# Moving softmax scaling from VectorE to ScalarE in a four-layer cross-attention kernel

### What is the reference?

```python
def _L0_xattn_ref(hidden_states, encoder_hidden_states, ...):   # L1 and L3 alike
    q = hidden_states @ Wq            # (B, 112, 1024)
    k = encoder_hidden_states @ Wk    # (B, 375, 1024)
    v = encoder_hidden_states @ Wv
    ...
    logits = jnp.einsum('bhqd,bhkd->bhqk', q, k) * scale
    logits = logits + col_bias[None, None, :, :]
    probs = jax.nn.softmax(logits, axis=-1)
    out = jnp.einsum('bhqk,bhkd->bhqd', probs, v)
    out = out.transpose(0, 2, 1, 3).reshape(B, HW, HEADS * HEAD_DIM)
    return out @ Wo + bo + residual

def _L2_xattn_ref(x, cond, wq, wk, wv, wo, norm_w):
    xn = rmsnorm(x, norm_w)
    ...
    attn = jax.nn.softmax(scores.astype(jnp.float32), axis=-1)
    out = jnp.einsum('bgrts,bsgd->btgrd', attn, v).reshape(B, T, N_HEADS * HEAD_DIM)
    return residual + out @ wo
```

### What does the change do?

A table now names the engine that scales each head of a pair, for each layer. In the first layer ScalarE scales both heads instead of VectorE. In the second and the small layer ScalarE scales the first head instead of VectorE, and GpSimd scales the second as before. The last layer keeps VectorE. ScalarE's scaling follows the pair's two exponentials at once, in place in `probs`, and waits for each head's reciprocal; TensorE's transposes wait for the engine in the table.

```diff
-POOL_NORM = (0, 1, 1, 0)
+NORM = (("act", "act"), ("act", "pool"), ("act", "pool"), ("dve", "dve"))

-def pool_heads(n):
-    return sum(POOL_NORM[i // PAIRS] for i in range(n))
+def normed(engine, n, e):
+    return sum(NORM[i // PAIRS][j] == engine for i in range(n + 1) for j in range(2) if (i, j) <= (n, e))

             def transpose(n):
                 for e in range(2):
-                    if e == 1 and POOL_NORM[n // PAIRS]:
-                        pe.wait_ge(sems["pool_norm"], pool_heads(n + 1))
-                    else:
-                        pe.wait_ge(sems["dve_norm"], 2 * n - pool_heads(n) + e + 1)
+                    engine = NORM[n // PAIRS][e]
+                    pe.wait_ge(sems[f"{engine}_norm"], normed(engine, n, e))

+            def scale_probs(n):          # ScalarE
+                for e in range(2):
+                    if NORM[n // PAIRS][e] == "act":
+                        act.wait_ge(sems["dve_inv"], 2 * n + e + 1)
+                        copy(probs[:, n % HELD, e, :], probs[:, n % HELD, e, :], row_inv[:, n % HELD, e:e + 1]).then_inc(sems["act_norm"], 1)

                 if scored is not None:
                     exp(scored)
+                    scale_probs(scored)
                     scored = None

             def normalise(n):            # VectorE
                 ...
-                    if e == 0 or not POOL_NORM[n // PAIRS]:
+                    if NORM[n // PAIRS][e] == "dve":
                         dve.wait_ge(sems["dve_inv"], 2 * n + e + 1)
                         nc.vector.tensor_scalar(probs[...], probs[...], row_inv[...], None, ALU.mult).then_inc(sems["dve_norm"], 1)
```

More of the change, by code:

```diff
@@ L250, in program @@
             pe_p pe_s pe_t pe_pv pe_wo
-            act_ctx act_wk act_wv act_wk2 act_p act_exp act_t act_o act_root
+            act_ctx act_wk act_wv act_wk2 act_p act_exp act_norm act_t act_o act_root
             dve_ctx dve_p dve_wv dve_max dve_inv dve_norm dve_t dve_o dve_acc dve_step dve_table dve_ms dve_xn
@@ L892, in _ @@
                     scored = None
-                if step[0] == "scores" and POOL_NORM[step[1] // PAIRS]:
+                if step[0] == "scores" and "pool" in NORM[step[1] // PAIRS]:
                     scored = step[1]
```

### What did one profiled run look like?

One profiled execution on the slowest core, in us unless ns is written; L12 is line 12 of the kernel. 1 busy time (PEld: TensorE's weight loads), 2 busy tenths in 40 slices (PEclk: granted clock), 3 DMA queues, 4 the chain that ended last, 5 costly groups with the idle time before them and its releaser, 6 DMA issues.

```text
span 228.2 us, 4435 instructions; the slowest of 8 cores (226.6 to 228.2 us)
## 1 busy us (share of the span) xinstructions
PE 217.3 (95%) x1542; PEld 193.8 (85%) x1542; DVE 157.0 (69%) x460; ACT 128.2 (56%) x336; POOL 83.7 (37%) x117
## 2 busy tenths in 40 slices
PE   5499999999999999999999999999999899999994
PEld 5358999899988999899988898888987799888892
DVE  0455578975798545858669874588988258778981
ACT  2144478655667433578557457279676327455650
POOL 1032726952376040229957360026862600000000
DMA  5899879972202571003632203000000000000000
GB/s 117 253 326 294 269 206 288 319 285 96 92 10 85 207 264 80 4 0 95 177 100 95 92 0 95 1 0 3 0 0 1 3 0 4 0 0 3 0 3 20
DMA packets 8293, 22.18 MB, mean 97 GB/s; under 512 B 880, under 2 KB 3808, under 8 KB 7888
## 3 DMA queue, kind: packets, MB, share of 16 engines
q1 hardware_dynamic: 8272, 21.90, 30.8%
HBM read 21.78 MB, written 0.11 MB: 96 GB/s over the span
## 4 chain that ended last, share of the span: by engine, by line
PE 87%; DVE 4%; DMA 3%; issue 2%; ACT 2%; SPq 1%; POOL 1%; DVEq 0%; ACTq 0%
PE bank L359 53%; PE bank L478 10%; PE bank L463 7%; PE bank L520 5%; PE bank L402 4%; DMA wk_raw<-in_wk 3%; PE bank L369 3%; PE bank L495 2%; PE bank L456 1%; DVE pT_lo L663 1%; PE bank L427 1%; POOL probs L860 1%; ACT pT_hi L542 1%; ACT probs L585 1%; ACT v_hi L542 1%
## 5 line engine op out<-in xcount | busy, mean ns | idle before, releaser
L839 POOL TENSOR_TENSOR wv_lo<-wv_raw,wv_hi 128x256 fp32r<-128x256 f32 (+1 forms) x46 | 34.3, 778 | 31.6 <-ACT wv_hi L542 31.6
L359 PE MATMUL bank<-wv_hi,ctxT_hi 128*125 128x256 f32 (+1 forms) x144 | 43.3, 301 | 0.1
L839 POOL TENSOR_TENSOR wk_lo<-wk_raw,wk_hi 128x256 fp32r<-128x256 f32 (+1 forms) x45 | 33.6, 776 | 24.1 <-ACT wk_hi L542 24.1
L359 PE MATMUL bank<-wv_hi,ctxT_lo 128*125 128x256 f32 (+1 forms) x144 | 40.8, 283 | 0.0
L359 PE MATMUL bank<-wv_lo,ctxT_hi 128*125 128x256 f32 (+1 forms) x144 | 40.7, 283 | 0.0
L585 ACT ACTIVATE probs<-probs,neg_max 112x375 f32<-112x375 f32 x64 | 38.2, 605 | 0.0
L542 ACT ACTIVATE pT_hi<-bank 125x336 fp32r<-125x336 f32 x64 | 25.5, 446 | 16.3 <-PE bank L478 16.2
L359 PE MATMUL bank<-ctxT_hi,wk_hi 128*128 128x376 f32 x92 | 32.6, 355 | 0.0
L663 DVE TENSOR_TENSOR pT_lo<-bank,pT_hi 125x336 fp32r<-125x336 f32 x64 | 29.6, 502 | 3.7 <-ACT pT_hi L542 3.5
L359 PE MATMUL bank<-ctxT_lo,wk_hi 128*128 128x376 f32 x92 | 30.8, 335 | 0.0
L359 PE MATMUL bank<-ctxT_hi,wk_lo 128*128 128x376 f32 x92 | 30.7, 333 | 0.0
(11 more groups left out here) (95 smaller groups left out, 443.3 us busy)
## 6 DMA issues: line engine op xcount, KB each, us to landing
wv_raw<-in_wv SPq DMA_DIRECT2D x11, 512.0 KB, 5.2
wk_raw<-in_wk SPq DMA_DIRECT2D x11, 512.0 KB, 4.7
wo<-in_wo SPq DMA_DIRECT2D x3, 1024.0 KB, 13.9
x_wq<-in_wq SPq DMA_DIRECT2D x2, 1024.0 KB, 9.5
wk_raw<-in_wk SPq DMA_DIRECT2D x3, 256.0 KB, 7.7
x_wq<-in_wq SPq DMA_DIRECT2D x1, 768.0 KB, 11.2
ctx_raw<-in_ctxT SPq DMA_DIRECT2D x2, 376.0 KB, 6.0
wv_raw<-in_wv_wide SPq DMA_DIRECT2D x1, 640.0 KB, 5.1
```

Source lines behind the costliest of these rows:

```text
L359: last = nc.tensor.matmul(dst, lhs(a, c), rhs(b, c), start=(i == 0), stop=(i == total - 1))
L839: return nc.gpsimd.tensor_tensor(dst, raw, hi.bitcast(F32), ALU.subtract)
```

### How fast was the old version?

| what | value |
|---|---|
| time, median of 3 | 230.29 us (230.22 to 230.86) |
| the profiled execution: its time, its span | 230.1 us, 228.2 us |
| spans of the 8 cores | 226.6 to 228.2 us |
| busy: TensorE, VectorE | 217.3 us (95%), 157.0 us (69%) |
| busy: ScalarE, GpSimd | 128.2 us (56%), 83.7 us (37%) |
| chain that ended last: TensorE, VectorE, ScalarE, GpSimd | 87%, 4%, 2%, 1% |

### What was expected?

TensorE was taken to bound the first two layers and be not quite full in the small one. About 0.5 us added against up to 0.4 us saved gave +0.1 us: 230.4 us, between 229.4 and 231.9.

### Did it help?

New time over old: 1.0055, so slower.

| what | before | after |
|---|---|---|
| time, median of 7 | 230.58 us | 231.81 us |
| ratio, with its 95% interval | | 1.0055 [1.004, 1.0069] |
| spans of the 8 cores | 226.6 to 228.2 us | 227.5 to 230.0 us |
| busy: TensorE, VectorE | 217.3, 157.0 us | 219.3, 139.9 us |
| busy: ScalarE, GpSimd | 128.2, 83.7 us | 142.9, 82.8 us |

The change made the kernel 1.23 us slower. To find where, the profiled execution of each kernel is cut at seven starts on TensorE: the first and the last transpose of `probs`, the transposes of x ahead of the second, the small and the last layer (the turn of x), and the small layer's first and last scores. The table has the median over the 8 cores; the 4.3 us from the small layer's turn of x to its first scores are left out, as they are the same in both. TensorE runs the same list of work in both kernels, so the stretches can be set side by side.

A forecast was written before the change was run, and what follows sets the result against it.

The forecast's parts named there:

- The first layer is worth 0: First layer: ScalarE gets about 1 us more per pair, rising from 64% to about 80%; TensorE should not notice; worth 0.
- The second layer was counted with the first: First two layers: TensorE bounds the kernel, busy 20.00 of 20 us in the second, with room on VectorE and ScalarE.
- The transposes wait for GpSimd's longer scaling: Small layer: GpSimd scales the second head in 811 ns and transposes wait for it, so ScalarE's 483 ns is hidden.
- The new copy stands before pT_hi at the small layer's end: Small layer's end: the chain runs through pT_hi, then pT_lo; the copy ahead adds about 0.5 us once.
- VectorE drops a scaling in the next pair: Small layer's end: VectorE makes one scaling less in the next pair, worth up to 0.4 us.
- ScalarE was put at 21.8 us: Small layer: eight copies bring ScalarE from 17.9 to about 21.8 of 25 us.
- The copy was sized at 483 ns: ScalarE's 32 new 112x375 copies, priced by the nearest row, a 128x376 copy of 483 ns: 15.5 us more there.
- The way to a slower kernel that the forecast named: Small layer's first pair and last three: late copies delay pT_hi or high parts, 4 x 0.5 us, 232.3 us; slower 0.33.

### Why the prediction's likeliest case was 1.4 us too low

The main cause of the slower time: ScalarE works its list in order, and in the second and the small layer the new copy (the scaling of one head, 0.5 us) stands ahead of pT_hi, the high part of a pair's transposed probabilities, and of the weights' high parts, for which VectorE, GpSimd and in the end TensorE wait. With the 16 copies of those two layers alone the kernel lost 1.6 us (1.1 to 2.2). With all 32 copies, but the 7 that stood ahead of pT_hi of the pair before put behind it, it lost 0.3 us (0 to 0.6).

The forecast was 230.4 us, no change to speak of, at most 231.9; measured were 231.81 us against 230.58. Of the miss, 0.3 us is the kernel before: the forecast started from 230.29 us, the median of 3 executions, and the median of 7 is 230.58. The other 1.1 us is the change itself, put at +0.1 and measured at +1.23. The time lies 0.09 us inside the stated range, and that is luck: two losses of about 0.5 us each had been put at nothing.

- The first layer is worth 0, since ScalarE rises only to 80% and TensorE works ahead: right. That layer took 49.8 us before and after, ScalarE reached 19.46 of 25 us, and with the first layer's copies alone the ratio was 1.000 [0.999, 1.001].
- The second layer was counted with the first as bound by TensorE with room beside it, and no loss was put there: wrong, and the first step that failed. It lost 0.45 us. A window from the middle of it, with TensorE at 20.00 of 20 us and ScalarE at about 11, says nothing of the layer's last pairs, which lie outside it. There two projection pieces stand between a pair's scores and the next transposes, so ScalarE takes exponentials and scaling ahead of pT_hi of the pair before. pT_lo, the low part that VectorE makes from pT_hi, and with it the next transposes, come about 0.3 us later; the rest, about 0.2 us, was lost at one earlier pair, in a wait for GpSimd's scaling. With those 7 copies put behind pT_hi the layer took 59.9 us, against 60.05 before the change.
- The transposes wait for GpSimd's longer scaling, so the copy beside it is hidden: this holds for the head and misses what stands behind the copy, the second step that failed. TensorE hardly waited for ScalarE's scaled heads (0.2 us, once). But the copies of three pairs made wk_hi, ScalarE's high part of the next key weights, about 0.7 us later (10.7 us behind the small layer's first scores, 10.0 before). GpSimd's splits of 5.6 us, which make the low parts of the key and value weights, began that much later, and its scaling of the fourth pair stood behind them: TensorE waited 0.5 us more. With VectorE scaling as before, and 32 copies that no other engine waits for added at the same places, the picture was the same (+1.95 us, of it 0.7 us of waiting at that fourth pair). With GpSimd's scaling put between the splits, on top of the 7 copies moved, that wait was gone, and the kernel took 231.64 us against 232.05 for the kernel before on the same chip. GpSimd's order alone was not tried on the kernel before, which lost about 0.3 us at that place too.
- The new copy stands before pT_hi at the small layer's end and adds about 0.5 us once: right in place and size. TensorE waited 0.53 us for pT_lo there, where it had not waited before.
- VectorE drops a scaling in the next pair, worth up to 0.4 us: the mechanism was right and the size half of it. VectorE's scaling no longer stood between the pair's two reciprocals, so GpSimd's scaling of the second head began 0.28 us behind the exponential and not 0.49, and about 0.2 us came back. With the added copies, where VectorE kept its scalings, it was 0.50 us again and nothing came back. The stretch lost 0.4 us net, where the sum had +0.1.
- In a stretch of 25 us of the small layer ScalarE was put at 21.8 us, with all eight copies of the layer counted in; six start in it, and ScalarE reached 20.25 us. No term of the sum hung on it.
- The copy was sized at 483 ns by a 128x376 copy out of a bank. It took 602 ns, the next instruction starting 0.50 us after it. For the queue behind it the 0.50 counts, so this did not move the sum. The Trainium skill's page "ScalarE: Activation LUTs" (What ACT_TABLE_LOAD costs) gives such an instruction 186 ns plus 0.833 ns an element plus 93 ns for an operand that is a pointer, with 93 ns of overlap; an estimate from it is 591 ns and 498 ns to the next. The trace agrees.

The way to a slower kernel that the forecast named, ScalarE's late pT_hi at the small layer's ends, was one of the true ones, but only one of its four places paid, with 0.6 us at the last pair but one. At the first pair the first head's transposes came 0.3 us later and a wait for GpSimd's second head shrank by as much. So its price of 4 x 0.5 us was too high for that layer, which lost 0.9 us, and 0.5 us were lost through GpSimd. It was held to be the less likely case.

The Trainium skill's page "Perfetto Trace Analysis" (Optimizing Scalar/DVE Operations) says that offloading some work to ScalarE may make sense when VectorE is saturated. The trace agrees from the other side: VectorE was busy 69% of the span, and giving it 17 us of rest bought 0.2 us at one pair.

### What carries over to other kernels?

When work moves to an engine with room, list what stands behind it in that engine's order and follow each item to the engine that sets the end; the busy share says nothing about it. Put the moved work behind what others wait for: the 32 copies cost 1.2 us, and 0.3 us once the 7 ahead of pT_hi stood behind it. Look one engine further as well: a copy on ScalarE that came 0.7 us later also held up a 0.8 us scaling on GpSimd, which stood behind 5.6 us of splits, and half of these could wait.

### What did the runs show of the hardware?

VectorE's scaling of 112x375 had two speeds. In the kernel before, over all layers, and then in the last layer alone (min/median/max ns):

```profile
L732 DVE TENSOR_SCALAR probs<-probs,row_inv x48: 414/417/1020, 29.0 to 219.8; 112x375 f32<-112x375 f32 x48
```

```profile
L732 DVE TENSOR_SCALAR probs<-probs,row_inv x16: 415/416/419, 189.3 to 219.8; 112x375 f32<-112x375 f32 x16
```

While the last layer's scalings ran, GpSimd had nothing to do and all took 415 to 419 ns. Over all layers, set beside GpSimd's instructions in the same trace, the 33 scalings during which none of them ran took 414 to 419 ns; of the 15 that overlapped with one, 14 took 475 to 1020 ns and one took 415. The mean of 536 ns, by which the prediction priced VectorE's scaling, mixes both. The Trainium skill's page "SBUF — State Buffer" (SBUF: two separate sides) says that a VectorE instruction in a mode that uses two ports and a GpSimd instruction hold one shared pair of ports in turn, and that the loser waits. The rows agree with it; no run took GpSimd's work away to show it.

In the runs of the experiments the kernel before was 1.5 to 1.8 us slower than in those of the result. In their profiles TensorE's granted clock fell early, as these windows show for the kernel with the first layer's copies alone (length, busy of TensorE, its weight loads, VectorE, ScalarE, GpSimd, then the granted clock):

```profile
12.00:26.00 14.00, 14.00 (x69) 10.70 (x70) 7.03 (x15) 6.21 (x11) 5.12 (x6) 0.92 1.00 297
26.00:40.00 14.00, 14.00 (x100) 12.93 (x99) 7.61 (x25) 10.15 (x25) 6.28 (x9) 0.89 0.75 231
40.00:80.00 40.00, 40.00 (x293) 36.76 (x292) 24.18 (x72) 30.46 (x76) 21.87 (x30) 1.00 0.44 152
```

From 12 to 26 us the mean granted clock was 0.92 of full speed (2.4 GHz) and from 26 to 40 us 0.89, with TensorE busy for all of both and for half of the 12 us ahead of them; after that it was 1.00 up to 80 us. In the profile of the kernel before that the result goes by it was 1.00 in the same stretches. The stretches of the second and the small layer lie behind it, and are alike in both (60.1 and 25.6 us with the first layer's copies alone, 60.05 and 25.6 before the change).
